# Linear layers with 192 features as chunks of 128 and 64 rows instead of three of 64

## The diff under test

A linear pair no longer runs as three chunks of 64 features in two lanes. The features are cut as 128 and 64. For the first half the 128 features come as a product over all 128 partitions; then the first half's last 64 features (lane 0) and the second half's last 64 (lane 1) follow in the two lanes; then the second half's 128 features as a product over all partitions. The second half's bank is taken after the first product, and each half's completion is signalled by itself. Chunk tiles still have three columns: 0 is the first half's 128 features, 1 the second half's, 2 the two halves' 64 features in two lanes. Weights stand as two columns, the second held in both lanes. The loads of x and of the weights, the rows of ctx and mid, the norm and the residual on GpSimd are cut to match: 12 norm operations for the middle rows instead of 6, and 4 products for the residual instead of 2.

```diff
@@ -323,7 +323,9 @@
 STEP_UNITS = 2 * STEP_TILES
 STEP_SPANS = 2 * SPANS
-DC = D // LANE
+WIDE = 2 * LANE
+DC = 3
 MAX_FROM = 53
...
@@ -407,7 +409,7 @@
 BANKS = 3
 JOB = {name: i for i, name in enumerate(job_names())}
-N_PROJ, N_MLP, N_NORM = 2 * 4 + 4, 2 * 4 + 6, 2
+N_PROJ, N_MLP, N_NORM = 3 * 4 + 4, 3 * 4 + 6, 2
 N_STACK = 2 * 2 * len(Q_PARTS)
 N_MAX = 2 * PARTS
 START_OPS = 5
...
@@ -530,17 +532,22 @@
         @block.sync
         def _(sp):
             def load_input(n):
-                rows = state_d[slot_of_input(n)].rearrange("(p l t) (c d) -> l p (t c) d", l=2, t=T // 2, d=LANE)
+                rows = state_d[slot_of_input(n)].rearrange("(p l t) d -> l p t d", l=2, t=T // 2)
                 for half in range(2):
-                    sp.dma_start(x_in.rearrange("p t c f -> p (t c) f")[:, :, half * LANE:(half + 1) * LANE], rows[half]
-                                 ).then_inc(x_loaded, 16)
+                    sp.dma_start(x_in[:, :, half, :], rows[half][:, :, 0:WIDE]).then_inc(x_loaded, 16)
+                    sp.dma_start(x_in[:, :, 2, half * LANE:(half + 1) * LANE], rows[half][:, :, WIDE:D]).then_inc(x_loaded, 16)
+            def chunks(tile, src):
+                yield tile[:, 0], src[0:WIDE]
+                for lane in (0, LANE):
+                    yield tile[lane:lane + LANE, 1], src[WIDE:D]
             def load_projection(y):
                 for dst, src in (
-                        *((tile[lane:lane + LANE], w[name][y].rearrange("(k p) n -> p k n", p=LANE))
-                          for tile, name in ((wq, "Wq"), (wk, "Wk"), (wcv[:, :, 0:D], "Wc"), (wcv[:, :, D:2 * D], "Wv"))
-                          for lane in (0, LANE)),
+                        *(pair for tile, name in ((wq, "Wq"), (wk, "Wk"), (wcv[:, :, 0:D], "Wc"), (wcv[:, :, D:2 * D], "Wv"))
+                          for pair in chunks(tile, w[name][y])),
                         (bcv[:, 0:D], w["bc"][y].partition_broadcast(P)),
                         (bcv[:, D:2 * D], w["bv"][y].partition_broadcast(P)),
                         (bq_col[:], w["bq"][y].rearrange("(k p) -> p k", p=DM)),
...
@@ -708,25 +713,30 @@
                                                    src[:, half * 3 + t, m * DM:(m + 1) * DM], ident[0:P, 0:P])
                     done.add(last)
-            def both_lanes(names, product, parts=1):
-                banks = [take(*name) for name in names]
+            def both_halves(names, product, parts=1):
+                first = take(*names[0])
                 for i in range(parts):
-                    for c in range(DC):
-                        for half in range(2):
-                            last = product(i, c, half, slice(half * LANE, (half + 1) * LANE), banks[half])
-                            if i == parts - 1 and c == DC - 1:
-                                done.add(last)
+                    product(i, 0, slice(0, WIDE), 0, 0, first, True, False)
+                    if i == 0:
+                        second = take(*names[1])
+                    last = product(i, 0, slice(0, LANE), 2, 1, first, False, True)
+                    if i == parts - 1:
+                        done.add(last)
+                    product(i, 1, slice(LANE, WIDE), 2, 1, second, True, False)
+                    last = product(i, 1, slice(0, WIDE), 1, 0, second, False, True)
+                done.add(last)
             def project_cv(n, t):
-                both_lanes([("cv", n, t + 3 * half) for half in range(2)], lambda i, c, half, lane, bank: mm(
-                    job_ps[0:P, bank, 0:2 * D], xT[lane, c, t * P:(t + 1) * P], wcv[lane, c, :], c == 0, c == DC - 1))
+                both_halves([("cv", n, t + 3 * half) for half in range(2)], lambda i, half, rows, c, k, bank, start, stop: mm(
+                    job_ps[0:P, bank, 0:2 * D], xT[rows, c, t * P:(t + 1) * P], wcv[rows, k, :], start, stop))
             def project_t(name, n, weights, m):
-                both_lanes([(name, n, 2 * m + half) for half in range(2)], lambda i, c, half, lane, bank: mm(
-                    job_ps[0:DM, bank, 0:HALF], weights[lane, c, m * DM:(m + 1) * DM], xT[lane, c, :], c == 0, c == DC - 1))
+                both_halves([(name, n, 2 * m + half) for half in range(2)], lambda i, half, rows, c, k, bank, start, stop: mm(
+                    job_ps[0:DM, bank, 0:HALF], weights[rows, k, m * DM:(m + 1) * DM], xT[rows, c, :], start, stop))
             def scores(n, at, pair):
...
@@ -802,14 +812,14 @@
             def output_projection(n, i):
                 tiles = PROJ_TILES[i]
-                both_lanes([("proj", n, i, half) for half in range(2)], lambda i, c, half, lane, bank: mm(
-                    job_ps[0:P, bank, i * D:(i + 1) * D], featT[lane, c, tiles[i] * P:(tiles[i] + 1) * P], wo[lane, c, :],
-                    c == 0, c == DC - 1), len(tiles))
+                both_halves([("proj", n, i, half) for half in range(2)], lambda i, half, rows, c, k, bank, start, stop: mm(
+                    job_ps[0:P, bank, i * D:(i + 1) * D], featT[rows, c, tiles[i] * P:(tiles[i] + 1) * P], wo[rows, k, :],
+                    start, stop), len(tiles))
             def mlp_in(n, m):
-                both_lanes([("hid", n, 2 * m + half) for half in range(2)], lambda i, c, half, lane, bank: mm(
-                    job_ps[:, bank, 0:HALF], wi[lane, c, m * 128:(m + 1) * 128], featT[lane, c, :], c == 0, c == DC - 1))
+                both_halves([("hid", n, 2 * m + half) for half in range(2)], lambda i, half, rows, c, k, bank, start, stop: mm(
+                    job_ps[:, bank, 0:HALF], wi[rows, k, m * 128:(m + 1) * 128], featT[rows, c, :], start, stop))
             def mlp_out(n, t):
                 if t == 0:
...
@@ -1053,7 +1063,7 @@
             def out_rows(gh):
                 g, half = divmod(gh, 2)
-                return ctxt[:, :, g, half * LANE:(half + 1) * LANE]
+                return ctxt[:, :, half, g * LANE:(g + 1) * LANE] if g < 2 else ctxt[:, :, 2, half * LANE:(half + 1) * LANE]
             def add_out(span):
...
@@ -1233,14 +1243,16 @@
                 after(nc.gpsimd.tensor_tensor(rstd[:], mean_var[:, :, 1], mean_gap[:], ALU.add))
                 after(nc.gpsimd.tensor_tensor(rstd[:], rstd[:], minus_half[:, 0:T], ALU.pow))
                 for t in range(T):
-                    nc.gpsimd.tensor_scalar(rows_of(t), x1[:, t, :].rearrange("p (c d) -> p c d", d=LANE),
-                                            mean_var[:, t, 0:1], rstd[:, t:t + 1], ALU.subtract, ALU.mult).then_inc(normed, 1)
+                    for to, cols in rows_of(t):
+                        nc.gpsimd.tensor_scalar(to, x1[:, t, cols], mean_var[:, t, 0:1], rstd[:, t:t + 1],
+                                                ALU.subtract, ALU.mult).then_inc(normed, 1)
             def middle_rows(t):
-                return mid[:, t % 3, :, t // 3 * LANE:(t // 3 + 1) * LANE]
+                half, t = divmod(t, T // 2)
+                return (mid[:, t, half, :], slice(0, WIDE)), (mid[:, t, 2, half * LANE:(half + 1) * LANE], slice(WIDE, D))
             def result_rows(t):
-                return x1[:, t, :].rearrange("p (c d) -> p c d", d=LANE)
+                return (x1[:, t, :], slice(0, D)),
             def place_v(n, g):
...
@@ -1256,14 +1268,14 @@
             def middle_residual(n):
-                gp.wait_ge(normed1, T * (n + 1))
+                gp.wait_ge(normed1, 2 * T * (n + 1))
                 gp.wait_ge(resid_in, n + 1)
                 for half in range(2):
-                    order.add(nc.gpsimd.tensor_tensor(
-                        resid[:, 3 * half:3 * half + 3, :].rearrange("p t (c d) -> p t c d", d=LANE),
-                        mid[:, :, :, half * LANE:(half + 1) * LANE],
-                        g1[:, :].rearrange("p (c d) -> p c d", d=LANE)[:, None, :, :].broadcast_to([P, T // 2, DC, LANE]),
-                        ALU.mult))
+                    for src, cols in ((mid[:, :, half, :], slice(0, WIDE)),
+                                      (mid[:, :, 2, half * LANE:(half + 1) * LANE], slice(WIDE, D))):
+                        width = cols.stop - cols.start
+                        order.add(nc.gpsimd.tensor_tensor(resid[:, 3 * half:3 * half + 3, cols], src,
+                                                          g1[:, None, cols].broadcast_to([P, T // 2, width]), ALU.mult))
                 gp.wait_ge(pool, order.now())
                 after(nc.gpsimd.tensor_tensor(resid[:], resid[:], b1[:, None, :].broadcast_to([P, T, D]), ALU.add))
                 nc.gpsimd.tensor_tensor(resid[:], resid[:], bo2[:, None, :].broadcast_to([P, T, D]),
```

## The program it belongs to

```python
# B=8 sequences of 1024 tokens, D=192 features; the best 717 tokens (by a linear score) are kept
h = top_tokens(x)                                    # (8, 717, 192)
y = layernorm(h)
for i in range(4):                                   # L=4 attention layers, 12 heads of 16
    q, k, v, c = (heads(y @ W[i] + b[i]) for W, b in qkvc)
    p1 = softmax(1 - cosine(c, c) + eye)
    p2 = softmax(q @ k.T / 4)
    ctx = (0.5 * p1 + 0.5 * p2) @ v
    mid = layer_norm(ctx @ Wo[i] + bo[i] + y) * g1[i] + b1[i]
    y = layer_norm(gelu(mid @ Wi[i] + bi[i]) @ Wo2[i] + bo2[i] + mid) * g2[i] + b2[i]   # Wi: 192 x 768
h = h + y
h = h + experts(layernorm(h))                        # 8 experts of 64 features, one a token
```

## Baseline

| What | Value |
| --- | --- |
| time, median of 3 runs | 6706.51 us (6700.77 to 6728.33) |
| profiled execution | 6721.12 us |
| its span, 117505 instructions | 6719.4 us |
| PE busy | 5729.5 us (85%), 44861 matmuls |
| PEld busy | 3217.2 us (48%) |
| VectorE busy | 3999.6 us (60%) |
| ScalarE busy | 3909.3 us (58%) |
| GpSimd busy | 2074.7 us (31%) |
| granted TensorE clock, mean | 0.96 |
| exponentials (L966) | 3258.2 us in 4608, 772 ns each |

### Its profile

How to read it: one execution, slowest core, us unless ns; L and a number is a source line. 1 busy time by engine, 2 the same in 40 slices (tenths; PEclk the granted TensorE clock), 3 DMA queues, 4 the chain that set the end, 5 groups by cost and what they waited for, 6 DMA issues and landing times. The chain is left out here.

```text
span 6719.4 us, 117505 instructions
## 1 busy us (share of the span) xinstructions
PE 5729.5 (85%) x44861; PEld 3217.2 (48%) x44861; DVE 3999.6 (60%) x9254; ACT 3909.3 (58%) x5640; POOL 2074.7 (31%) x1606
## 2 busy tenths in 40 slices
PE   0389988898898998888889889988898998898698
PEld 0145544455454554444445445544454554444466
DVE  7566656666666665666666666666666666664244
ACT  0066666666666666666666666666666666666110
POOL 3213232333323333333332333332333333332200
PEclk9799999999999999999999999999999999999676
DMA  3632233333343222333343322233343333321111
GB/s 115 129 61 53 53 64 64 71 71 79 64 82 69 50 54 58 69 74 71 71 80 71 64 49 60 55 78 64 71 87 71 71 64 71 59 53 28 32 30 33
DMA packets 277549, 438.16 MB, mean 65 GB/s; under 512 B 125725, under 2 KB 150245, under 8 KB 276885
## 3 DMA queue, kind: packets, MB, share of 16 engines
q1 hardware_dynamic: 273941, 424.61, 31.2%
q0 software_dynamic: 3072, 6.30, 0.3%
HBM read 289.49 MB, written 139.02 MB: 64 GB/s over the span
## 5 line engine op out<-in xcount | busy, mean ns | idle before, releaser
L966 ACT ACTIVATE la_prob<-la_score 120x720 f32<-120x720 f32 x4608 | 3258.2, 772 | 1450.1 <-PE la_score L681 1438.2
L1089 DVE TENSOR_REDUCE la_neg_max<-la_job 120x1 f32<-120x360 f32 (+1 forms) x4608 | 2235.0, 524 | 1246.7 <-PE la_job L681 1227.4
L681 PE MATMUL la_out<-la_prob,la_v_aug 120*32 120x360 f32 (+1 forms) x18432 | 1677.4, 482 | 0.6 <-ACT la_prob L966 0.6
L681 PE MATMUL la_job<-la_k_stack,la_q_stack 48*120 48x360 f32 x4608 | 1135.0, 395 | 149.6 <-DVE la_hid L1022 41.2
L681 PEld LDWEIGHTS la_job<-la_k_stack,la_q_stack 48*120 48x120 f32 x4608 | 544.7, 180 | 1014.5 <-issue 690.4
L681 PE MATMUL la_score<-la_q_stack,la_k_stack 50*120 50x360 f32 x4608 | 731.4, 369 | 184.0 <-ACT la_prob L966 184.0
L681 PE MATMUL la_score<-la_c_stack,la_d_stack 48*120 48x360 f32 x4608 | 743.6, 382 | 83.3 <-ACT la_prob L966 63.4
L681 PEld LDWEIGHTS la_out<-la_prob,la_v_aug 120*32 120x32 f32 (+1 forms) x18432 | 487.8, 110 | 650.8 <-issue 518.5
L681 PEld LDWEIGHTS la_score<-la_q_stack,la_k_stack 50*120 50x120 f32 x4608 | 406.5, 180 | 399.2 <-ACT la_prob L966 339.1
L1275 POOL TENSOR_TENSOR la_part<-la_opT,la_part 96x1440 fp32r<-96x1440 f32 x96 | 313.0, 3260 | 819.0 <-DVE la_part L1031 819.0
L1283 POOL TENSOR_TENSOR la_opT<-la_c_tok 120x1152 f32<-120x1152 f32 x32 | 67.4, 2107 | 1565.3 <-DVE la_c_tok L995 1565.3
(11 more groups left out here) (171 smaller groups left out, 5645.7 us busy)
## 6 DMA issues: line engine op xcount, KB each, us to landing
parts_scratch<-la_part SPq DMA_DIRECT2D x192, 540.0 KB, 5.5
la_q_stack<-parts_scratch SPq DMA_DIRECT2D x576, 90.0 KB, 3.3
la_k_stack<-parts_scratch SPq DMA_DIRECT2D x576, 90.0 KB, 4.1
la_c_stack<-parts_scratch SPq DMA_DIRECT2D x576, 90.0 KB, 4.6
la_d_stack<-parts_scratch SPq DMA_DIRECT2D x576, 90.0 KB, 5.3
la_c_tok<-state_scratch SPq DMA_DIRECT2D x64, 270.0 KB, 5.4
la_resid<-state_scratch SPq DMA_DIRECT2D x32, 540.0 KB, 8.7
state_scratch<-la_x SPq DMA_DIRECT2D x32, 540.0 KB, 9.6
```

Of the source, the lines that this page charges most:

```text
L681: return nc.tensor.matmul(out, a, b, start=start, stop=stop)
L966: nc.scalar.activation(prob[:, at % 3, 2 * pair:2 * pair + 2, :], score_ps[0:P, 2 * pair:2 * pair + 2, 0:HALF], ACT.Exp, scale=-1.0 if at ...
L1089: nc.vector.tensor_reduce(neg_max[:, g, half, col:col + 1], keys, AX.XY, ALU.max, negate=True).then_inc(bank_free[bank], 1)
```

## Measured

Run time went down by 2.9%.

The changed kernel takes 6516.55 us (median of 4, 6507.68 to 6529.20) beside 6712.01 us for the kernel before (4 runs, 6700.77 to 6728.33): a ratio of 0.9708, with a 95% interval of 0.9681 to 0.9736. That is faster by 2.9%, some 196 us.

What follows compares the result with a forecast made beforehand. TensorE, busy for 85% of the span, was taken to bound the kernel where the change acts. 6706.5 us less 239 for bank waits plus 30 for passes gave about 6500 us, 8 times in 10 within 6410 to 6620.

Steps and rivals of the forecast that it cites:

- TensorE bounds the kernel where the jobs lie, so what it gains counts: At linear jobs between two attention tiles: TensorE, busy 85% against ScalarE's 58%, bounds the kernel; its gain counts almost fully.
- The waits for banks go: 281 us of recorded idle, of which 239 us should count: Around linear pairs: idle waiting for PSUM banks, 281 us over the kernel, goes; 85% of it, 239 us, is gained.
- 0.39 + 0.20: Around one pair: 0.39 us idle before its first pass and 0.20 us before the next maximum product both go.
- A pair still takes seven steps of 0.27 us; the passes cost at most 56 us and likely 30: In 512 linear pairs: seven steps before and after; four solo passes cost 0.11 us a pair, at most 56, taken 30.
- the early start that I had put at about nothing: Scores behind a pair: they lose their early start on lane 0, but their second lane waited anyway; cost about nothing.
- My bound: On the passes' cost: four solo passes a pair, 0.11 us, times 512 pairs make at most 56 us.
- The slow case that I named: Unhidden 128-row weight loads, early start costing 138 us plus 56, bank waits becoming exponential waits: 6900 us; slower 0.06.
- GpSimd's smaller, more numerous operations have slack at 31% busy: On GpSimd: its smaller, more numerous operations after the change have slack, as it is busy 31%; no cost was given.

## Afterwards

### Why the prediction was right, and where its terms were wrong

A linear pair is the products of one block of weights with both halves of the rows, each half in a PSUM bank of its own; behind it come scores, two maximum products (which VectorE reduces) and the values product `la_out`.

The main cause: the change takes the pair's second PSUM bank after the first product instead of ahead of it, so that TensorE starts a pair without waiting for a bank, and it ends the first half ahead of the second, so that the second maximum product finds a bank free. The 128-row products themselves cost time. With both bank effects undone and only the chunks of 128 and 64 rows left, the kernel took 6908.55 us, 1.0245 of the kernel before (1.0200 to 1.0290). With only the second bank taken late, in the old kernel of 64-row products, it took 6476.42 us, 0.9603 (0.9558 to 0.9647), less than the whole change at 0.9708. There `la_out` still started 0.94 us behind the first maximum product (0.93 before), so that gain is the pairs' earlier start alone.

- *TensorE bounds the kernel where the jobs lie, so what it gains counts.* Right. Away from the first one, the time from one Wi pair to the next fell from 5.64 to 5.11 us, and TensorE's idle ahead of scores that waited for exponentials rose only from 247.4 to 261.9 us over the kernel.
- *The waits for banks go: 281 us of recorded idle, of which 239 us should count.* Right in kind, too small. The idle that the maxima on VectorE had ended before Wi (69.7 us), Wcv (11.9), Wq (22.7), Wk (22.7) and Wo (17.5) is gone, and so are 51.8 us before Wcv. But recorded idle understates a wait: the second maximum product after a Wi pair was shown with 0.26 us, while the values product started 0.93 us after the first maximum product, where 0.25 us is the distance with the change. Records of matmuls overlap, and idle is counted only from the end of the last one. Passes that start every 0.30 us have records of 0.46 us. Around one Wi pair the change saved 0.46 us ahead and 0.68 us behind, 1.14 us, where I had counted 0.39 + 0.20. Measured from the kernel that had only the chunks (1.0245), taking the second bank late gave 4.2 points (hundredths of the ratio, to 0.9827) and signalling the first half early 3.7 (to 0.9871); the two together gave 5.4 points, some 360 us, and not the sum. One cause shows in the traces, VectorE's product `la_ctx` that gets longer (see GpSimd below): its mean is 754 ns with the change, 685 with the chunks and the late take, 580 with the chunks and the early signal and 398 with the chunks alone. Whether that is all of it was not tried.
- *A pair still takes seven steps of 0.27 us; the passes cost at most 56 us and likely 30.* This is the term that was mis-sized. The two lanes were not staggered, as I had read them, but ran two at a time (starts 2966.32 and 2966.35, then 2966.62 and 2966.66), in six steps of 0.30 us. A Wi pair's time to the first maximum product behind it went from 2.22 to 2.83 us, 0.61 us more: its last pass starts 2.02 us after its first instead of 1.62, and some 0.2 us more lie behind the last pass, where the scores lost the early start that I had put at about nothing. The chunks alone made the kernel 2.45% slower, about 165 us of 6712. My bound had the weight loads of solo passes in it and missed the changes between the whole array and the two lanes. The slow case that I named had 190 us here, close to what was measured; what it had wrong was that the bank waits would turn into waits for the exponentials.
- *Why such a change costs.* In the order 128, 64 and 64, 128 rows, a Wi pair holds the next scores back for 2.41 us (3052.48 to 3054.89 in the trace after the change); with the two 128-row products first and the lanes last, next to scores that are in lanes too, the same eight passes did for 1.85 us. That order has two switches fewer, and at the first maximum product 0.38 us of the saving are left (2.45 against 2.83 us). Both halves signalled by the last pass, that kernel took 6559.0 us and the one with the order of the change 6631.43 us, 72 more (though the intervals of the ratios overlap, 0.9704 to 0.9809 and 0.9770 to 0.9883). It is not the 128 rows as such: in the changed kernel the passes of 64 rows have the same mean as those of 128, 519 and 520 ns, where 481 was the mean before, and where two 128-row products follow each other their passes start 0.30 us apart (3062.93, 3063.23, 3063.54), like passes in lanes. The weight loads show it. Before, the twelve of a Wi pair follow each other, each beside the pass ahead of its own; after, they start in bursts, the first of each with the product that needs it, and not ahead:

```profile
2965.91 1.54 PEld L681 LDWEIGHTS la_job<-la_featT,la_wi 64*128 64x128 f32 x12 [0.66 <-issue]
```

```profile
3035.30 0.30 PEld L687 LDWEIGHTS la_job<-la_featT,la_wi 128*128 128x128 f32 x2 [0.23 <-issue]
3036.10 0.30 PEld L687 LDWEIGHTS la_job<-la_featT,la_wi 64*128 64x128 f32 x4 [0.51 <-DVE la_neg_max L1099]
3036.90 0.30 PEld L687 LDWEIGHTS la_job<-la_featT,la_wi 128*128 128x128 f32 x2 [0.50 <-issue]
3037.71 0.18 PEld L687 LDWEIGHTS la_score<-la_c_stack,la_d_stack 48*120 48x120 f32 x2 [0.51 <-issue]
```

  A product of two passes takes 0.80 us instead of 0.60, so 0.2 us a switch: in the starts (3035.30, 3035.70, 3036.10) the first pass after a switch is followed by the next after 0.41 us and the last one before a switch after 0.39, not 0.30. No run parts what of this is waiting for the old passes and what is the weight load that can no longer start ahead. The Trainium skill, "TensorEngine Tiling (Array Packing)", section Key Properties, says that changing the tiling mode, not just the tile, drains TensorE. The trace agrees in that each such change costs time, and adds the 0.2 us, for which the page has no figure.
- *GpSimd's smaller, more numerous operations have slack at 31% busy.* Wrong, and this is a cost that I did not have in the sum. Its busy time rose by 79 us (2074.7 to 2154.2), and that by itself held nothing up. But it shifted its split of k (3.24 us) over VectorE's product of ctx, which has two inputs in SBUF: in 31 of 32 steps this product then lasted 2.84 us in the middle instead of 0.35, the first Wi pair's eviction came after it, and that pair took 6.45 us instead of 5.1 as a mean. With one addition of 2.67 us left out on GpSimd (the bias bo2) the product was short again and the changed kernel took 6458.24 us, 0.9585 (0.9553 to 0.9618), against 0.9708: 1.2 points, about 80 us by the ratios and 47 by the spans of the profiled executions (6517.3 and 6470.3). The first Wi pair's 1.3 us make 42 us over 32 steps, and that much of it is the overlap's; the rest may be the missing addition itself and stays open. The change has 2.5 us a step more on GpSimd (79 us over 32), and in the old layout with the late take alone the split ended only 0.3 us ahead of that product. The Trainium skill, "GPSIMD Engine Reference", section Specifications, says that GpSimd shares its SBUF interfaces with VectorE and contends with instructions that have two SBUF inputs; the trace agrees: in 30 of the 31 steps the stretched product ended 0.21 or 0.22 us behind the split, whenever it had begun.
- *The fewer DMA packets* (251871 instead of 277549) bring nothing that can be seen: the kernel with the chunks and their loads but the old bank order is slower than the one before, and the kernel with the old layout and 277547 packets is faster than the change once its second bank is taken late.

So 6500 us came out close to 6516.55 by luck in the sizes: the mechanism was right, and two errors offset each other. The bank waits were worth some 360 us with the overlap on GpSimd already taken off, where I had 239, and the passes cost some 165 us, where I had 30: 6712 - 360 + 165 is 6517.

### What to carry to other kernels

When a pair of products takes two banks of a small ring, take the second just before the first pass that writes it: that one moved wait was worth 4.0% in the old layout (6476.42 us beside some 6740), with no other edit. Judge a wait by the distance from start to start of the instructions around it, since the idle that is shown can be less than half of it (0.26 us shown, 0.68 lost). Before filling the array's rows, count the switches between the whole array and lanes, and look at what GpSimd's added work will slide over on VectorE, however low its busy share.

### What was not expected of the hardware

Two lanes of 64 rows fall out of step and stay so when one of them waits at the start, and then their passes don't start in the order of the program: with the late take alone, lane 0 had started all its Wi passes and TensorE had begun the next scores (3022.99) before lane 1 started its last two Wi passes (3023.22 and 3023.53), which stand ahead of the scores in the program. A switch between 128 rows and lanes costs 0.2 us at 360 columns of float32, and so eight passes held the next scores back for longer (2.41 us) than twelve in lanes (1.62 us, 2965.94 to 2967.56 before). A VectorE product of 0.35 us with both inputs in SBUF lasted up to 2.93 us beside GpSimd's 3.24 us operation, and ended 0.21 or 0.22 us behind it in 30 steps.
